# Expert stage of a transformer block on eight cores: order of casts, weight gathers and Gelu banks changed

## What was changed

VectorE handles the previous unit's bias sum and scaling first in a unit, then the next unit's turned rows, then the casts, and the 16 casts of a run are spread over five units. Both halves of W1 are gathered after the whole product with W1 of the unit before, and both halves of W2 after the whole product with W2; a matrix has one semaphore. The order of GpSimd's issues changes with that. The Gelu inputs rotate over three PSUM banks; the turned rows keep one, and are turned inside the W1 product. The first loads of `wst` wait until the rows of three units are gathered. The halves of a weight row lie next to each other in memory.

```diff
+GB = (4, 5, 7)
@@ sync engine
+            for u in range(2):
+                e.wait_ge(s_zg[u], 16)
             for i in range(4):
                 o = 12 + i
                 e.wait_ge(s_tu, i + 1)
...
-            e.wait_ge(s_idx, 1)
+            e.wait_ge(s_zg[2], 16)
             for r in range(1, NRUN):
@@ GpSimd
-            def w_gather(u, q):
-
+            def w1_gather(u):
                 h = u // CAP % 2
-                e.wait_ge(s_h if q < 2 else s_m2, 16 * (u - 1) + 8 * (q % 2 + 1))
...
+                e.wait_ge(s_h, 16 * u)
+                for q in range(2):
+                    col = (1 + q) * NU + u
+                    e.indirect_dma_start(out=W1s[h][:, q * 8192:(q + 1) * 8192], out_offset=None, in_=w1_in,
+                                         in_offset=bass.IndirectOffsetOnAxis(idx[:, col:col + 1], 0),
+                                         bounds_check=last_w, oob_is_err=False).then_inc(s_wg[h][0], 16)
+
+            def w2_gather(u):
+                h = u // CAP % 2
+                e.wait_ge(s_m2, 16 * u)
...
             for u in range(NU):
-                n = u + 1
-                same = n if n < NU and n % CAP else None
-                if u + 5 < NU:
-                    list_gather(u + 5)
+                if u % CAP:
+                    w2_gather(u)
+                if u + 6 < NU:
+                    list_gather(u + 6)
+                if u == 1:
+                    u_stored(e)
+                if u >= 1:
+                    y_scatter(u - 1)
                 if u % CAP:
                     b2_gather(u)
-                if same:
-                    w_gather(same, 0)
-                    w_gather(same, 1)
-                if u >= 1:
-                    y_scatter(u - 1)
-                if u + 3 < NU:
-                    z_gather(u + 3)
-                if same:
-                    w_gather(same, 2)
-                    w_gather(same, 3)
+                if u + 4 < NU:
+                    z_gather(u + 4)
+                if (u + 1) % CAP:
+                    w1_gather(u + 1)
@@ TensorE
-            def loaded(u, q):
+            def loaded(u, w, q):
                 r, i = u // CAP, u % CAP
                 if i:
-                    e.wait_ge(s_wg[r % 2][q], 16 * ((CAP - 1) * (r // 2) + i))
+                    e.wait_ge(s_wg[r % 2][w], 32 * ((CAP - 1) * (r // 2) + i))
...
-                        loaded(u, fc // 8)
-                    if n >= 8 and n % 4 == 0:
-                        e.wait_ge(s_ge, n - 4)
-                    bk, c0 = 4 + n // 4 % 2, n % 4 * 128
+                        loaded(u, 0, fc // 8)
+                    if fc == (4 if u else 12) and u + 1 < NU:
+                        turn(u + 1)
+                    if n >= 12 and n % 4 == 0:
+                        e.wait_ge(s_ge, n - 8)
+                    bk, c0 = GB[n // 4 % 3], n % 4 * 128
@@ VectorE
             def casts(u):
-
                 run, i = u // CAP + 1, u % CAP
-                if run >= NRUN or i >= 4:
+                if run >= NRUN:
                     return
-                if i == 0 and run >= 2:
-                    e.wait_ge(s_m2, 16 * CAP * (run - 1))
-                for k in range(4 * i, 4 * i + 4):
+                for k in range(NPC):
+                    if k * CAP // NPC != i:
+                        continue
...
-            for u in range(NU):
-                r, i = u // CAP, u % CAP
-                casts(u)
-                if u + 1 < NU:
-                    turned(u + 1)
-                if u + 1 < NU // 4:
-                    biases(u + 1)
...
+            for u in range(NU):
+                if u >= 1:
+                    sums(u - 1)
+                if u + 1 < NU:
+                    turned(u + 1)
+                if u + 4 < NU:
+                    tokens(u + 4)
+                casts(u)
+                if u + 1 < NU // 4:
+                    biases(u + 1)
+            sums(NU - 1)
```

More of the change, by code:

```diff
@@ L169, in build_core_program @@
     wo_in = din("wo", [128, 8, 1024], F32)
-    w1_in = din("w1", [E * 2 * 128, 8192], F32)
-    w2_in = din("w2", [E * 2 * 128, 8192], F32)
+    w1_in = din("w1", [E * 256, 8192], F32)
+    w2_in = din("w2", [E * 256, 8192], F32)
     b1_in = din("b1h", [128, E * 16], F32)
@@ L296, in ap, with rows_of @@
             return bass.AP(tensor=a.tensor, offset=a.offset + off, ap=[a.ap[0]] + dims)
+        def rows_of(w, e_):
+            return bass.AP(tensor=w.tensor, offset=e_ * 128 * 16384, ap=[[16384, 128], [1, 16384]])
         def sem(name):
@@ L329, in build_core_program @@
         s_cv = sem("s_cv")
-        s_wg = [[sem("s_wg%d_%d" % (h, q)) for q in range(4)] for h in range(2)]
+        s_wg = [[sem("s_wg%d_%d" % (h, q)) for q in range(2)] for h in range(2)]
         s_l = [sem("s_l%d" % k) for k in range(4)]
@@ L439, in _ @@
                     src = w1_in if k < 8 else w2_in
-                    r0 = r * 256 + (k % 8) // 4 * 128
-                    e.dma_start(out=wst[n % 3][:, :], in_=src[r0:r0 + 128, k % 4 * 2048:k % 4 * 2048 + 2048]
+                    e.dma_start(out=wst[n % 3][:, :],
+                                in_=rows_of(src, r)[:, k % 8 * 2048:k % 8 * 2048 + 2048]
                                 ).then_inc(s_ws[n % 3], 16)
@@ L483, in first_w1 @@
                 e.dma_start(out=W1s[0][:, q * 4096:(q + 1) * 4096],
-                            in_=w1_in[q // 2 * 128:q // 2 * 128 + 128, q % 2 * 4096:q % 2 * 4096 + 4096]
+                            in_=rows_of(w1_in, 0)[:, q * 4096:(q + 1) * 4096]
                             ).then_inc(s_w0[q // 2], 16)
@@ L488, in first_w2 @@
                 e.dma_start(out=W2s[0][:, q * 4096:(q + 1) * 4096],
-                            in_=w2_in[q // 2 * 128:q // 2 * 128 + 128, q % 2 * 4096:q % 2 * 4096 + 4096]
+                            in_=rows_of(w2_in, 0)[:, q * 4096:(q + 1) * 4096]
                             ).then_inc(s_w0[2 + q // 2], 16)
@@ L552, in b2_gather @@
                                      bounds_check=last_b2, oob_is_err=False).then_inc(s_b2g[h], 16)
-            def w_gather(u, q):
+            def w1_gather(u):
                 h = u // CAP % 2
-                e.wait_ge(s_h if q < 2 else s_m2, 16 * (u - 1) + 8 * (q % 2 + 1))
[L558 to L563, removed]
+                e.wait_ge(s_h, 16 * u)
[7 more added lines that the diff above has]
+                e.wait_ge(s_m2, 16 * u)
+                for q in range(2):
+                    col = (1 + q) * NU + u
+                    e.indirect_dma_start(out=W2s[h][:, q * 8192:(q + 1) * 8192], out_offset=None, in_=w2_in,
+                                         in_offset=bass.IndirectOffsetOnAxis(idx[:, col:col + 1], 0),
+                                         bounds_check=last_w, oob_is_err=False).then_inc(s_wg[h][1], 16)
             def y_scatter(u):
@@ L575, in _ @@
             list_gather(0)
-            e.wait_ge(s_zs, 16 * 16)
-            z_gather(0)
-            e.wait_ge(s_idx, 1)
+            e.wait_ge(s_idx, 2)
             for u in range(1, 4):
                 list_gather(u)
[L581 to L584, removed]
-            for u in range(NU):
-                n = u + 1
-                same = n if n < NU and n % CAP else None
-                if u + 5 < NU:
-                    list_gather(u + 5)
+            e.wait_ge(s_zs, 16 * 16)
+            for u in range(3):
+                z_gather(u)
+            for u in range(4, 6):
+                list_gather(u)
+            z_gather(3)
+            for u in range(NU):
+                if u % CAP:
[6 more added lines that the diff above has]
+                    y_scatter(u - 1)
                 if u % CAP:
                     b2_gather(u)
-                if same:
-                    w_gather(same, 0)
-                    w_gather(same, 1)
-                if u >= 1:
-                    y_scatter(u - 1)
-                if u + 3 < NU:
-                    z_gather(u + 3)
-                if same:
-                    w_gather(same, 2)
-                    w_gather(same, 3)
+                if u + 4 < NU:
+                    z_gather(u + 4)
+                if (u + 1) % CAP:
+                    w1_gather(u + 1)
             y_scatter(NU - 1)
@@ L787, in turn @@
                 e.wait_ge(s_zg[u % 4], 16 * (u // 4 + 1))
-                if u >= 2:
-                    e.wait_ge(s_te, u - 1)
+                if u >= 1:
+                    e.wait_ge(s_te, u)
                 for cc in range(8):
-                    r = e.transpose(pbf(6 + u % 2)[:, cc * 128:(cc + 1) * 128], zg[u % 4][:, cc * 128:(cc + 1) * 128],
-                                    ident)
+                    r = e.transpose(pbf(6)[:, cc * 128:(cc + 1) * 128], zg[u % 4][:, cc * 128:(cc + 1) * 128], ident)
                 r.then_inc(s_t, 1)
-            def loaded(u, q):
+            def loaded(u, w, q):
                 r, i = u // CAP, u % CAP
                 if i:
-                    e.wait_ge(s_wg[r % 2][q], 16 * ((CAP - 1) * (r // 2) + i))
```

(57 more changed lines are left out.)

## The program it belongs to

```python
# x: (8, 2048, 1024), 16 heads, 8 experts, top 2, hidden 2048
x = x + layernorm(attention(layernorm(x)))          # causal, with a linear bias per key
z1 = layernorm(x)
z = layernorm(z1)
probs = softmax(z @ rW + rb)
w = top2(probs) / sum(top2(probs))
hid = gelu(z @ W1[e] + b1[e])                        # 1024 -> 2048
out = hid @ W2[e] + b2[e]                            # 2048 -> 1024
mixed = sum_e w[e] * out[e]
x = x + layernorm(z1 + mixed)
```

## Baseline

| | before |
|---|---|
| time, median of 3 | 1439.25 us |
| lowest, highest | 1439.22, 1449.96 us |
| the profiled execution: its time, span of its slowest core | 1443.24, 1441.7 us |
| spans of the eight cores | 1408.8 to 1441.7 us |
| PE, DVE, ACT, POOL busy | 81%, 51%, 42%, 28% |
| DMA queue of direct loads, of software-made transfers (share of 16 engines) | 39.1%, 19.0% |

### One profiled run, no edit

One profiled execution on the slowest core, in us unless ns is written; L12 is line 12 of the kernel. 1 busy time (PEld: TensorE's weight loads), 2 busy tenths in 40 slices (PEclk: granted clock), 3 DMA queues, 4 the chain that ended last, 5 costly groups with the idle time before them and its releaser, 6 DMA issues.

```text
span 1441.7 us, 31433 instructions; the slowest of 8 cores (1408.8 to 1441.7 us)
## 1 busy us (share of the span) xinstructions
PE 1171.6 (81%) x10099; PEld 635.0 (44%) x10099; DVE 739.1 (51%) x1602; ACT 612.0 (42%) x1877; POOL 402.9 (28%) x343
## 2 busy tenths in 40 slices
PE   3799999889999989923887997989978899888910
PEld 1333233322332322313665665656656667566700
DVE  4665866684553745473645544454443444432238
ACT  1345566756678778641222222222222222222327
POOL 2000000100010000123464445645445464543400
PEclk9999999999999999856999999999989999999965
DMA  9903112211061415427987868979688796949267
GB/s 206 165 9 97 65 63 81 80 68 34 35 136 42 111 53 136 102 88 225 298 229 214 257 174 266 277 228 285 191 265 233 229 273 197 306 96 278 35 192 300
DMA packets 76362, 238.64 MB, mean 166 GB/s; under 512 B 29936, under 2 KB 33392, under 8 KB 60656
## 3 DMA queue, kind: packets, MB, share of 16 engines
q1 hardware_dynamic: 36224, 187.70, 39.1%
q0 software_dynamic: 39984, 48.93, 19.0%
HBM read 756.34 MB, written 53.22 MB: 562 GB/s over the span
## 4 chain that ended last, share of the span: by engine, by line
PE 59%; DMA 20%; issue 6%; DVE 6%; DVEq 3%; ACT 3%; POOL 2%; ACTq 0%; POOLq 0%; SPq 0%
PE pb L818 14%; PE pb L830 13%; PE pb L629 8%; PE pb L685 6%; PE pb L712 5%; DMA W2a<-w,idx 5%; DMA W1b<-w,idx 4%; PE pb L638 4%; DMA W2b<-w,idx 3%; PE pb L717 3%; PE pb L648 3%; DMA W1a<-w,idx 3%; DMA WV<-wv 2%; DVEq L986 2%; ACT slab L876 1%
## 5 line engine op out<-in xcount | busy, mean ns | idle before, releaser
L876 ACT ACTIVATE slab<-pb 128x512 bf16<-128x512 f32 (+3 forms) x896 | 316.1, 478 | 187.1 <-PE pb L685 185.4
L967 ACT ACTIVATE hT<-pb,b1p 128x128 bf16<-128x128 f32 x624 | 176.6, 371 | 510.4 <-PE pb L818 508.6
L830 PE MATMUL pb<-W2b,hT 128*128 128x512 bf16 x640 | 148.8, 393 | 18.8 <-DMA W2b<-w,idx 18.8
L520 POOL DMA_INDIRECT tab<-dat,posi x24 | 24.3, 1014 | 488.4 <-DVE posi L1075 485.1
L830 PE MATMUL pb<-W2a,hT 128*128 128x512 bf16 x640 | 145.7, 387 | 15.6 <-DMA W2a<-w,idx 15.6
L712 PE MATMUL pb<-slab,VS 128*64 128x512 bf16 (+3 forms) x640 | 125.8, 380 | 12.5 <-DVE slab L1157 10.6
L717 PE MATMUL pb<-slab,FS 128*64 128x512 bf16 (+3 forms) x640 | 118.6, 359 | 0.0
L818 PE MATMUL pb<-zTa,W1a 128*128 128x128 bf16 x1536 | 97.3, 226 | 21.3 <-DMA W1a<-w,idx 7.1
L830 PEld LDWEIGHTS pb<-W2b,hT 128*128 128x128 bf16 x640 | 63.4, 101 | 95.9 <-issue 29.4
L818 PEld LDWEIGHTS pb<-zTa,W1a 128*128 128x128 bf16 x1536 | 92.7, 102 | 28.4 <-issue 26.9
L830 PEld LDWEIGHTS pb<-W2a,hT 128*128 128x128 bf16 x640 | 62.5, 99 | 90.5 <-issue 22.4
(11 more groups left out here) (276 smaller groups left out, 1759.5 us busy)
## 6 DMA issues: line engine op xcount, KB each, us to landing
wst<-w SPq DMA_DIRECT2D x112, 1024.0 KB
x1f<-x1d SPq DMA_DIRECT2D x4, 2048.0 KB
accf<-accd SPq DMA_DIRECT2D x8, 1024.0 KB, 15.3
y<-accf SPq DMA_DIRECT2D x16, 512.0 KB, 6.5
xt<-x SPq DMA_DIRECT2D x15, 512.0 KB, 4.6
x1d<-xt SPq DMA_DIRECT2D x14, 512.0 KB, 2.8
accd<-at SPq DMA_DIRECT2D x12, 512.0 KB, 3.0
xr<-x SPq DMA_DIRECT2D x10, 512.0 KB, 4.5
```

The lines of the kernel that those rows point to most:

```text
L830: r = e.matmul(PB[2 * (u % 2) + hs][:, :], hT[u % 2][:, fc * 128:(fc + 1) * 128], W2s[h][:, fc * 1024 + hs * 512:fc * 1024 + hs * 512 + 51 ...
L876: r = e.activation(slab[it % 4][:, hp * 512 + a0:hp * 512 + a1], PB[2 * (it % 2) + hp][:, a0:a1], AF.Exp, bias=float(bias), scale=0.125)
L967: e.activation(hT[u % 2][:, fc * 128:(fc + 1) * 128], PB[bk][:, c0:c0 + 128], AF.Gelu, bias=b1[:, n:n + 1], scale=1.0).then_inc(s_ge, 1)
```

## Timing with the edit

The kernel now needs 5.7% more time.

The kernel after took 1520.67 and 1527.66 us, against 1439.84 us median of before on the same chip: ratio 1.057 (95% interval 1.048 to 1.066), slower by about 5.7%, or 82 us. In two more runs of the kernel after one die ran at a lower clock and the time was 1552.64 and 1568.41 us; such runs are left out of every ratio and median here.

The account below looks back on a forecast made before the run. TensorE was taken to set the pace in the expert stage, losing time to waits for gathers and Gelu. The terms 18 + 25 + 5 - 28 gave 20 us gained, 1419 us, with a range of 1385 to 1462 us.

Parts of the forecast that it names:

- The third Gelu bank: Expert stage, TensorE's waits for ScalarE's Gelu after the W1 product: nearly all of 18.6 us goes, 18 us in the sum.
- The W2 waits: Expert stage, TensorE's waits for W2 gathers: issued ahead of the scatter and next weight loads, 25 of 34.4 us saved.
- Holding back the first loads: Start, TensorE's 32.12 us idle before its first turn: rows no longer land behind the first loads, about 5 us saved.
- The step that failed: Expert stage, W1 gathers issued late: 1.6 us wait in each of 32 units, 50 us against 22.1, 28 lost.
- The 5 us that the prediction had first worked out: Expert stage, W1 wait per unit if a gather still takes 11.87 us to land against the W2 product's 6.91 us.
- The prediction's sentence for the other side: Expert stage: later casts start 1 MB loads as W1 gathers issue; 32 waits cost 160 us, about 1529 us; slower 0.21.

## Looking back

### Why the prediction was wrong

The main cause of the 5.7% is that TensorE waits for W1 gathers that move no data: 152.7 us instead of 37.8 us on core 7, and 141.9 instead of 35.5 us in the mean of the eight cores, while the waits for W2 fell from 30.8 us to nothing in that mean. Two parts of the change make these waits, and each does so alone in the kernel before. Issuing both halves only after the whole product and needing both at once made it 3.6% slower (1.028 to 1.044); issuing the 512 KB scatter ahead of the W1 gathers on the same queue made it 3.4% slower (1.028 to 1.039). With both taken out of the kernel after, what is left is 1.15% faster than before (ratio 0.984 to 0.993). 3.6 and 3.4 less 1.15 make 5.8, against 5.7 measured; each of these has an interval of half a point or more to either side, and the waits themselves do not add up so neatly (on core 1 those for W1 and W2 together grew by 57 us, by 60 us, and in the kernel after by 80 us), so the close match is partly chance.

The steps of the prediction, which forecast 20 us gained:

- The third Gelu bank would take away nearly all of 18.6 us of waits. They are gone in the kernel after, but that this is the bank's doing is not shown. On core 1 of the kernel before with only the scatter moved, which has two banks, they are gone too, and with only the halves gathered at once 4.4 us of them are left. The 18.6 us were also those of one core: the mean of the eight was 6.8 us before, 6.1 us with the halves at once, 2.5 us with the scatter moved and nothing in the kernel after. So there was less to gain, and how much of it the bank took stays open.
- The W2 waits would fall by 25 of 34.4 us. They vanished altogether. But it was no gift of the new order: with the scatter alone moved ahead of the W1 gathers the kernel lost its W2 waits too, and its W1 waits went from 22.1 to 116.6 us on core 1. The order of issue decides which matrix is waited for, and here the wait grew as it moved. Part of the reason may be that a wait for W1 gives W2 more time: in the unit of the kernel after that the timeline shows, the W2 gathers are issued at 911.0 and 912.3 us and their product begins at 923.6 us.
- Holding back the first loads would save about 5 us at the start. TensorE's wait before its first turn went from 29.5 to 22.6 us on core 7 and from 30.9 to 22.8 us in the mean, so 7 to 8 us; the step held, a little low.
- The step that failed: the prediction took 1.6 us for each wait for W1, 50 us in all, because "the casts over five units and the scatter issued earlier should thin the queue". The W1 waits were 29 of 5.3 us, 152.7 us in all on core 7. The scatter issued earlier did not thin the queue: alone in the kernel before it cost 3.4%; there the first W1 gather took 13.3 us to land instead of 11.2 us, in the median of the waits on core 1, and was issued about 1 us later in the mean, as GpSimd was held up by the scatter.
- The 5 us that the prediction had first worked out, 11.87 us to land less the 6.91 us of the W2 product, came close to the 5.3 us, but by luck: in the waits on core 7 of the kernel after the second gather took 8.5 us in the median from issue to landing, and it was issued 4.1 us and not 6.91 us before the W2 product's end, since GpSimd issues the row gather and the first half ahead of it. Both terms were too large, by about the same.
- A term was missing: after 26 of the 29 waits on core 7 the first 32 products take 2.9 to 3.6 us, after the other three 1.95 us. The stage's products took 639.1 us instead of 612.3 us on core 7, so 27 us more.

The prediction's sentence for the other side, 1529 us, came near the measured 1520.67 and 1527.66 us by its price, 5 us in each of 32 units, but its reason fell in part: it blamed the casts, moved to where their loads start together with the gathers. Putting the casts back made the kernel slower, both with the gathers at once (1.074 against 1.057) and with them by halves (1.040 against 1.013). That loads are under way at all is what makes an empty gather slow for the larger part (mostly 2.0 to 4.2 us with the loads cut to a sixteenth, 6.8 to 11.7 us with them). That the casts moved later start them at a bad time is not borne out.

Why the later casts help, I can only argue: with the old casts the scatter is issued in the same microsecond as the loads begin (868.46 and 868.89 us in the version with halves and casts put back), with the new ones in most units six to nine microseconds before the casts that let the loads go, and 1.3 us in about one unit of five. It was not tried apart. Nor were the third bank, the turn inside the product, the late first loads and the layout measured one by one.

### What to carry to other kernels

A gather that skips all its rows is not free: here it took 7 to 12 us to land while large loads were under way, so it needs an early issue too. When transfers are put in a new order on one queue, ask of each what now lies in front of it and how long the engine that waits can do without it. A wait that moves from one operand to the next is no gain, and can grow on the way. Here two halves of a transfer with a semaphore of their own were worth more than one semaphore less. Price every wait of some microseconds on TensorE with the slower products that may follow it. And where a wait vanishes, look whether another wait has swallowed it before the change gets the credit.

### What the runs showed of the hardware

On core 7 of the kernel after, the second of two empty gathers took 6.8 to 11.7 us from issue to arrival in the 29 waits for W1, with 1 MB loads under way from another queue; with these loads cut to 64 KB it took 2.0 to 4.2 us in most waits on core 1. The Trainium skill, page DMA: Bandwidth & Descriptors, section Queues, rings and completion order, has a rule for this: a transfer's semaphore increment is a strongly ordered write, which lands only after every earlier write of that DMA engine, across its queues. These traces agree with it, as an empty gather has no data of its own to wait for and still arrives late beside large loads; they do not tell it from plain sharing of the engines between the queues.

GpSimd's issue of an indirect transfer is held up while VectorE casts float32 to bfloat16. In the kernel before the row gather took 0.995 us in the median; in the kernel after, where it falls into a burst of three casts, 3.429 us. The tile view of the row gathers, before (core 1, from 660 us on) and after (core 7, from 670 us on), with the least, median and greatest duration in ns:

```profile
L542 POOL DMA_INDIRECT zg<-zd,toki x39: 940/995/1964, 670.6 to 1321.9; - x39
```

```profile
L548 POOL DMA_INDIRECT zg<-zd,toki x36: 944/3429/4390, 672.9 to 1376.9; - x36
```

The Trainium skill, page GPSIMD Engine Reference, section Key points, says that GpSimd shares its SBUF interfaces with VectorE and contends with VectorE's instructions in a two-port mode or with two inputs from SBUF. The traces agree that there is such a hold-up: in the unit shown the row gather begins at 901.20 us, 1 us into the burst of 3.49 us, and ends at 904.57 us, 0.8 us after the burst. In which mode the casts run no run here shows.
